# Feed-forward loop rotated: three hidden tiles of the next batch among the output tiles of the batch in front

**Profiler page.** How to read it: one execution, slowest core, us unless ns; L and a number is a source line. 1 busy time by engine, 2 the same in 40 slices (tenths; PEclk the granted TensorE clock), 3 DMA queues, 4 the chain that set the end, 5 groups by cost and what they waited for, 6 DMA issues and landing times. The chain is left out here.

```text
span 1138.4 us, 20012 instructions
## 1 busy us (share of the span) xinstructions
PE 1032.9 (91%) x6208; PEld 731.2 (64%) x6208; DVE 699.6 (61%) x2000; ACT 498.4 (44%) x877; POOL 466.5 (41%) x365
## 2 busy tenths in 40 slices
PE   4898999998988999898899999899777999999998
PEld 3665657666665766666575666667445777777775
DVE  5536745765574586557458555755555677777775
ACT  3233443433344343334434333443331876666665
POOL 4034554564355456435445653544562022222211
PEclk9889999999999999999999999999877999999999
DMA  6423445324444533444443344444522022222111
GB/s 221 97 90 68 109 100 149 92 64 109 129 108 89 149 87 81 108 118 108 97 133 94 94 107 117 107 91 102 157 69 66 9 74 74 74 74 74 57 53 37
DMA packets 64923, 109.19 MB, mean 96 GB/s; under 512 B 12098, under 2 KB 12610, under 8 KB 64708
## 3 DMA queue, kind: packets, MB, share of 16 engines
q1 hardware_dynamic: 64836, 108.06, 35.9%
HBM read 40.39 MB, written 16.78 MB: 50 GB/s over the span
## 5 line engine op out<-in xcount | busy, mean ns | idle before, releaser
L642 DVE CUSTOM_DVE_ANT_0 ps<-ps,causal_add 128x128 f32<-128x128 f32 (+3 forms) x512 | 239.9, 515 | 172.7 <-PE ps L870 168.9
L440 POOL TENSOR_SCALAR_AFFINE_SELECT probs<-probs 128x512 f32<-128x512 f32 x128 | 79.6, 634 | 364.9 <-ACT probs L558 364.9
L558 ACT ACTIVATE probs<-ps 128x512 f32<-128x512 f32 x320 | 181.9, 600 | 90.8 <-PE ps L891 85.3
L870 PE MATMUL ps<-qs 96*128 96x256 f32 (+2 forms) x512 | 149.1, 361 | 15.2 <-DVE rowmax L642 7.7
L891 PE MATMUL ps<-qs 128*128 128x256 f32 (+2 forms) x512 | 149.2, 358 | 10.8 <-ACT probs L558 5.6
L870 PEld LDWEIGHTS ps<-qs 96*128 96x128 f32 x512 | 88.3, 193 | 88.2 <-DVE rowmax L642 66.4
L829 PE MATMUL ps<-xnT,wqT 128*128 128x512 f32 x384 | 125.9, 400 | 5.9 <-DVE wqT L613 3.8
L891 PEld LDWEIGHTS ps<-qs 128*128 128x128 f32 x512 | 89.3, 194 | 56.3 <-ACT probs L558 38.5
L1228 DVE TENSOR_TENSOR hT<-gelu,hT 128x512 fp32r<-128x512 f32 x128 | 103.5, 828 | 35.0 <-ACT hT L1212 34.4
L829 PE MATMUL ps<-cxT,wkT 128*128 128x512 f32 x384 | 117.2, 398 | 0.0
L464 POOL TENSOR_TENSOR probs<-probs 128x1536 f32<-128x1536 f32 x31 | 108.5, 3500 | 20.0 <-PE ps L916 18.1
(11 more groups left out here) (112 smaller groups left out, 1481.8 us busy)
## 6 DMA issues: line engine op xcount, KB each, us to landing
qs<-qk SPq DMA_DIRECT2D x384, 128.0 KB, 2.4
xbuf<-in_x_dram SPq DMA_DIRECT2D x16, 1024.0 KB, 5.4
vc<-in_ctx_dram SPq DMA_DIRECT2D x8, 1024.0 KB, 5.5
x_scratch<-xbuf SPq DMA_DIRECT2D x32, 256.0 KB, 2.5
vc<-x_scratch SPq DMA_DIRECT2D x32, 256.0 KB, 2.7
out_dram<-result SPq DMA_DIRECT2D x32, 256.0 KB, 2.2
probs<-in_L_xattn_Wk_dram SPq DMA_DIRECT2D x1, 1024.0 KB, 7.6
probs<-in_L_xattn_Wq_dram SPq DMA_DIRECT2D x1, 1024.0 KB, 7.3
```

Of the source, the lines that this page charges most:

```text
L440: pool.affine_select(out=view, in_=view, compare_op=ALU.is_ge, fill=0.0, base=0, pattern=[[0, HG], [1, P]], channel_multiplier=-1).then_in ...
L558: nc.scalar.activation(probs[:, u, :], score_ps[u % 2][:, :], ACT.Exp, scale=SCALE).then_inc(exp_done, 1)
L642: return nc.vector.tensor_tensor_reduce(out=ps[:, c0:c1], in0=ps[:, c0:c1], in1=causal_add[:, S - (c1 - c0):S], scale=1.0, scalar=MASKED, ...
L870: return nc.tensor.matmul(ps[:, c0:c1], qs[0:M_ROW, slot, 0, h, qt * P:(qt + 1) * P], qs[0:M_ROW, slot, 1, h, 0:c1 - c0], start=True, stop ...
```

**Starting point.**

| what | before |
|---|---|
| time, median of 3 runs | 1142.76 us (1141.66 to 1143.64) |
| profiled execution | 1140.15 us, span 1138.4 us |
| TensorE busy in the span | 1032.9 us (91%) |
| TensorE busy in 978 to 1010 us, at granted clock 1.00 | 31.31 of 32 us |
| VectorE, ScalarE, GpSimd busy there | 23.63, 22.02, 7.78 us |
| gelu (L1205), mean of one | 689 ns |
| hi of h (L1212) | 626 ns |
| lo of h (L1228, out `hT`) | 828 ns |
| output evacuation (L1283) | 684 ns |
| `y` (L1174) | 1483 ns; idle before all 32: 136.7 us, 116.6 of it released by the output evacuation L1283 |

**Reference program.**

```python
x = x + xattn(_layernorm(x), ctx_1024, ...)
x = x + ffn(_layernorm(x), U1, V1, b1, U2, V2, b2)

def ffn(x, U1, V1, b1, U2, V2, b2):
    P = jnp.einsum('bsd,dr->bsr', x, U1)
    H = jax.nn.gelu(jnp.einsum('bsr,rf->bsf', P, V1) + b1)
    Q = jnp.einsum('bsf,fr->bsr', H, U2)
    return jnp.einsum('bsr,rd->bsd', Q, V2) + b2
```

**Change tried.** Tiles 0, 1 and 2 of `h` of a batch are no longer made at its start. For the first batch they stand behind its `p`; for the others TensorE's order at the end of the step in front becomes o0, o1, h0, o2, h1, o3, h2. The loop of a step starts at tile 3. ScalarE makes gelu 0, gelu 1, hi 0, gelu 2, hi 1 of the next batch behind the hi of `p`. VectorE makes lo 0 behind the evacuation of o2 and ahead of that of o3, and lo 1 behind that of o3. GpSimd and the DMA queue keep their programs.

```diff
@@ -1133,6 +1133,9 @@
 
         T_AT = {12: 0, 13: 1, 14: 2, 15: 3}
 
+        AHEAD = 3
+        H_AFTER = {1: 0, 2: 1, 3: 2}
+
         block = ctx.enter_context(nc.Block())
 
         @block.sync
@@ -1191,31 +1194,44 @@
                 act.wait_ge(gen_ready, use(j, False, "p") + 1)
                 nc.scalar.activation(pT[:, 0, :], bank(j, False, "p")[:, :], ACT.Copy).then_inc(rounded, 1)
 
+            def activated(j, m):
+                tiles = j * NF
+                act.wait_ge(h_ready, tiles + m + 1)
+                if not (isinstance(j, int) and j == 0 and m < RING):
+                    act.wait_ge(h_split, tiles + m + 1 - RING)
+                nc.scalar.activation(gelu[:, m % RING, :], h_ps[m % BANKS][:, :], ACT.Gelu_apprx_tanh,
+                                     bias=b1c[:, m:m + 1]).then_inc(gelu_done, 1)
+
+            def gelu_hi(j, n):
+                tiles = j * NF
+                act.wait_ge(gelu_done, tiles + n + 1)
+                if not (isinstance(j, int) and j == 0 and n < RING):
+                    act.wait_ge(h_used, tiles + n + 1 - RING)
+                nc.scalar.activation(hT[:, n % RING, 0, :], gelu[:, n % RING, :], ACT.Copy).then_inc(h_rounded, 1)
+
+            def ahead(j):
+                for m in range(AHEAD):
+                    activated(j, m)
+                    if m >= 1:
+                        gelu_hi(j, m - 1)
+
             for t in range(NT):
                 tile_hi(None, t)
             p_hi(None)
+            ahead(0)
 
             def step(j, last):
-                tiles = j * NF
-                for m in range(NF + 1):
+                for m in range(AHEAD, NF + 1):
                     if m < NF:
-                        act.wait_ge(h_ready, tiles + m + 1)
-                        if not (isinstance(j, int) and j == 0 and m < RING):
-                            act.wait_ge(h_split, tiles + m + 1 - RING)
-                        nc.scalar.activation(gelu[:, m % RING, :], h_ps[m % BANKS][:, :], ACT.Gelu_apprx_tanh,
-                                             bias=b1c[:, m:m + 1]).then_inc(gelu_done, 1)
-                    if m >= 1:
-                        n = m - 1
-                        act.wait_ge(gelu_done, tiles + n + 1)
-                        if not (isinstance(j, int) and j == 0 and n < RING):
-                            act.wait_ge(h_used, tiles + n + 1 - RING)
-                        nc.scalar.activation(hT[:, n % RING, 0, :], gelu[:, n % RING, :], ACT.Copy).then_inc(h_rounded, 1)
+                        activated(j, m)
+                    gelu_hi(j, m - 1)
                     if not last and m - 1 in T_AT:
                         tile_hi(j, T_AT[m - 1])
-                act.wait_ge(h_used, tiles + NF)
+                act.wait_ge(h_used, j * NF + NF)
                 nc.scalar.activation(qT[:, 0, :], q_ps[:, :], ACT.Copy).then_inc(q_rounded, 1)
                 if not last:
                     p_hi(j)
+                    ahead(j + 1)
 
             step(0, False)
             with act.Fori(1, B - 1) as j:
@@ -1257,11 +1273,16 @@
                 tile_lo(None, t)
             p_lo(None)
 
+            def gelu_lo(j, m):
+                dve.wait_ge(h_rounded, j * NF + m + 1)
+                minus(hT[:, m % RING, 1, :], gelu[:, m % RING, :], hT[:, m % RING, 0, :]).then_inc(h_split, 1)
+
+            for m in range(AHEAD - 1):
+                gelu_lo(0, m)
+
             def step(j, last):
-                tiles = j * NF
-                for m in range(NF):
-                    dve.wait_ge(h_rounded, tiles + m + 1)
-                    minus(hT[:, m % RING, 1, :], gelu[:, m % RING, :], hT[:, m % RING, 0, :]).then_inc(h_split, 1)
+                for m in range(AHEAD - 1, NF):
+                    gelu_lo(j, m)
                     if not last:
                         if 4 <= m < 4 + NT:
                             norm_stats(j, m - 4)
@@ -1281,6 +1302,8 @@
                     dve.wait_ge(gen_ready, use(j, last, ("o", t)) + 1)
                     dve.wait_ge(y_ready, j * NT + t + 1)
                     nc.vector.tensor_tensor(result[:, t, :], bank(j, last, ("o", t))[:, :], y[:, t, :], ALU.add).then_inc(evacuated, 1)
+                    if not last and 2 <= t < AHEAD + 1:
+                        gelu_lo(j + 1, t - 2)
 
             step(0, False)
             with dve.Fori(1, B - 1) as j:
@@ -1316,17 +1339,22 @@
             nc.tensor.matmul(bank(None, False, "b2")[:, :], ones_row[:, :], b2_row[:, :], start=True, stop=True).then_inc(gen_ready, 1)
             for t in range(NT):
                 tile(None, t)
+            def hidden(j, m):
+                if not (isinstance(j, int) and j == 0 and m < BANKS):
+                    pe.wait_ge(gelu_done, j * NF + m + 1 - BANKS)
+                summed(h_ps[m % BANKS], [(v1[:, i, m * P:(m + 1) * P], pT[:, i2, :]) for i, i2 in TERMS]).then_inc(h_ready, 1)
+
             first_product(None)
+            pe.wait_ge(evacuated, use(None, False, "p") + 1)
+            for m in range(AHEAD):
+                hidden(0, m)
 
             def step(j, last):
                 tiles = j * NF
 
-                pe.wait_ge(evacuated, (use(None, False, "p") if isinstance(j, int) and j == 0 else use(j - 1, False, "p")) + 1)
-                for m in range(NF + LAG):
+                for m in range(AHEAD, NF + LAG):
                     if m < NF:
-                        if not (isinstance(j, int) and j == 0 and m < BANKS):
-                            pe.wait_ge(gelu_done, tiles + m + 1 - BANKS)
-                        summed(h_ps[m % BANKS], [(v1[:, i, m * P:(m + 1) * P], pT[:, i2, :]) for i, i2 in TERMS]).then_inc(h_ready, 1)
+                        hidden(j, m)
                     if m >= LAG:
                         n = m - LAG
                         if n == 0 and not (isinstance(j, int) and j == 0):
@@ -1344,6 +1372,10 @@
                 for t in range(NT):
                     ps = claim(j, last, ("o", t))
                     summed(ps, [(qT[:, i, t * P:(t + 1) * P], v2[:, i2, :]) for i, i2 in TERMS]).then_inc(gen_ready, 1)
+                    if not last and t in H_AFTER:
+                        if H_AFTER[t] == 0:
+                            pe.wait_ge(evacuated, use(j, False, "p") + 1)
+                        hidden(j + 1, H_AFTER[t])
 
             step(0, False)
             with pe.Fori(1, B - 1) as j:
```

**Predicted.** The chain from o3's evacuation through y, loads and statistics was taken to set the period: 5.2 + 8.7 + 7.3 + 13.45 = 34.7 us. Six batches add 16.2 us, the last returns about 1: +15, 1158 us, range 1150 to 1163.

**Outcome.** Change in run time: +1.8%.

| | before | after |
|---|---|---|
| time, median (lowest to highest) | 1143.20 us (1141.66 to 1144.79), 6 runs | 1163.66 us (1161.48 to 1167.74), 6 runs |
| profiled execution, span | 1140.15 us, 1138.4 us | 1163.77 us, 1162.1 us |
| TensorE's waits for `hT` lo tiles (L1336 before, L1364 after) | 3.9 us | 13.8 us |
| VectorE's wait for the loads of the next tokens | 6.1 us | 13.6 us |
| lo of h, mean of one | 828 ns | 923 ns |

The ratio is 1.0183, 95% interval 1.0159 to 1.0207: the change makes the kernel slower by 20.5 us.

A forecast was written before the change was run, and what follows sets the result against it.

The forecast's parts named there:

- the 8.7 us from the start of `y` to the first statistics: In each feed-forward batch, the first statistics come 8.7 us after `y` began, the same as before the change.
- `y` would start 2.7 us later: At the batch boundary, `y` starts at 950.8 instead of 948.05, behind lo 0 and the evacuation of o3.
- From the first statistics to the first transpose 7.3 us, and 13.45 us from there to h0: The last two stretches of the 34.7 us period, taken from the timeline before the change.
- TensorE's wait for lo 0 goes, and 0.6 us of slow pace behind it: At q0, the change removes TensorE's 0.54 us wait for lo 0 and perhaps 0.6 us of slow pace behind it.
- Six batches of +2.7 and 1 us back at the end: Batches 1 to 6 add 16.2 us; the last batch, without statistics, gives back about 1 us: +15 us.
- The way to the other side: `y` and loads catch up beside idle VectorE; only removed waits count, 7 x 1.2 us less: 1134 us; faster 0.06.

**Why the prediction was right in its direction and too small.**

Forecast: 1158 us, 15 us slower, range 1150 to 1163. Measured: 1163.66, 20.5 us slower, just above the range. The step that failed is a term of the sum: the 8.7 us from the start of `y` to the first statistics, taken over unchanged, measured 9.18 us. The sum also had no term for falls of the granted clock, 1.1 us in all.

**The main cause was as predicted.** The change puts the evacuation of the last output tile o3 later, on TensorE behind h0 and h1 and on VectorE behind lo 0, and the next batch's chain hangs on it: `y`, the loads, the statistics, the first transpose. `y` started 2.5 us behind the place of o2 before the change and 5.1 us behind the same place after it. With the rotated order of TensorE, ScalarE and VectorE all kept, and only that dependence loosened (`y` waits tile by tile, three of four loads stand ahead of the store of o3), the kernel took 1134.9 us instead of 1163.7: the order of the three engines was not the cost by itself, the chain behind o3 was. These loosenings also take most of `y` out from beside the lo tiles, so this run does not part the late start of `y` from its slower pace; the rows of the changed kernel do: of 3.36 us more in a batch, 2.60 are the later start and 0.47 the stretch behind it. With VectorE's order alone put back (all four outputs evacuated, then lo 0 and lo 1) the kernel took 1157.7 us, so lo 0 ahead of o3 is worth about 6 us. The other 14.5 us stayed with o3 behind h0 and h1 on TensorE: `y` started 3.85 us behind h0 there, still 1.4 later than before the change, and the four took 6.80 us. With TensorE's order alone put back it took 1171.6, since o3 then waited for a lo 0 that came later still. With `y` waiting tile by tile, and nothing else changed, the rotated kernel took 1146.5 us, and the old order with the same edit 1140.2.

**`y` would start 2.7 us later:** right. It started 5.08 us behind h0, 5.2 was forecast.

**From the start of `y` to the first statistics 8.7 us, as before:** this is the term that was mis-sized. It took 9.18 us (958.41 to 967.59), 0.47 more in each of six batches, 2.8 us in all. The four `y` took 6.38 us instead of 5.93, and that is one `y` of the four: singly they took 1.29, 1.28, 1.74 and 1.74 us before, and 1.30, 1.74, 1.74 and 1.73 after. Before the change VectorE stood idle for 2.03 us, until 950.00, while the first two ran; now a lo starts 0.04 us behind the first `y`, and the three others run beside lo tiles throughout. VectorE's lo takes 1.77 us beside `y` and 0.68 alone; a `y` takes 1.27 us alone and 1.73 or 1.74 where a lo was running when it started. VectorE in the timeline of before, with its idle time in front:

```profile
950.00 5.73 DVE L1228 TENSOR_TENSOR hT<-gelu,hT 128x512 fp32r<-128x512 f32 x5 [2.03 <-ACT hT L1212]
```

The lo tiles of after between 958 and 965 us, and then the four `y` of one batch, before and after (durations in ns, min/median/max, then first and last start):

```profile
L1244 DVE TENSOR_TENSOR hT<-gelu,hT x4: 1772/1773/1807, 958.4 to 963.6; 128x512 fp32r<-128x512 f32 x4
```

```profile
L1174 POOL TENSOR_TENSOR y<-vc,b_all x4: 1281/1517/1744, 948.0 to 952.2; 128x512 f32<-128x512 f32 x4
...
L1177 POOL TENSOR_TENSOR y<-vc,b_all x4: 1297/1734/1742, 958.4 to 963.1; 128x512 f32<-128x512 f32 x4
```

The Trainium skill names the mechanism in "GPSIMD Engine Reference", in section 1, "Specifications", in the table of Trainium2 values: GpSimd shares its interfaces to SBUF with VectorE, and an instruction of VectorE with two inputs in SBUF contends for them. By that rule `y` had to slow as more of it came to lie beside lo tiles, and the trace agrees for three of the four: 1.73 or 1.74 us beside them, 1.27 without. The first, which starts just ahead of its lo, took 1.30.

**From the first statistics to the first transpose 7.3 us, and 13.45 us from there to h0:** right in four batches (974.91 - 967.59 = 7.32, and 988.42 - 974.91 = 13.51). In the other two the period was 0.55 us longer, 35.6 instead of 35.07 (931.98 to 939.86, 7.88 us, from the first statistics to the first transpose in one of them). There TensorE's wait of 1.9 us for lo 5 was followed by a granted clock of 0.50, 1.2 GHz, over 3 us. That is 1.1 us in all which the sum did not have. The windows of after, one batch with the fall and one without (PE busy, PEld, DVE, ACT, POOL, then the clock):

```profile
931.00:934.00 3.00, 1.11 (x5) 0.59 (x4) 2.02 (x4) 1.27 (x3) 0.00 (x0) 1.00 0.15 57
934.00:937.00 3.00, 3.00 (x9) 2.31 (x8) 3.00 (x9) 1.21 (x2) 0.29 (x1) 0.50 0.01 3
...
966.00:969.00 3.00, 1.13 (x6) 0.60 (x4) 1.41 (x3) 1.90 (x4) 0.00 (x0) 1.00 0.30 83
969.00:972.00 3.00, 3.00 (x13) 2.46 (x14) 3.00 (x8) 1.21 (x2) 0.00 (x0) 1.00 0.00 0
```

**TensorE's wait for lo 0 goes, and 0.6 us of slow pace behind it:** half right. The wait at q0 went. The slow pace stayed: the next `q` groups stood at 960.31, 962.00, 963.70 and 965.39, 1.7 us apart where 1.4 is the best pace, because the lo tiles took 1.77 us beside `y`. That cost nothing here, as the statistics were the later wait. How much the rotation is able to give shows only where the chain is slack: with the two loosenings the period was 31.11 us, and with `y` by tile alone on the old order, where VectorE waited for no load, it was 31.70, with 1.19 us of wait at q0 in each batch.

**Six batches of +2.7 and 1 us back at the end:** six periods of +3.36 (20.1 us), and 0.7 back. 3.36 is 2.60 for the start of `y`, where 2.7 was forecast, 0.47 for its pace and the loads, about 0.2 as the mean of the clock's falls, and 0.1 of scatter.

**The way to the other side,** that `y` beside an idle VectorE catches up: VectorE was busier beside `y`, not idler (7.22 of the 8 us from 958, against 5.73 of the 8 us from 948 before), and `y` slower.

**What to carry to other kernels.**

Before work of the next round is put in among the last work of this one, look for what the last piece releases: here one evacuation set free GpSimd, the loads and the statistics of a batch, and 2.6 us of delay there came back whole in every batch, while the wait that was removed was off the longer chain. A wait for "all tiles" and a queue whose program has loads behind stores are two such links, and loosening one of them shows the other. When two engines will overlap more than they did, take their durations from the stretch of the trace where they already overlap, not from the mean.

**What the runs showed of the hardware.**

- The 128x512 fp32 subtraction of VectorE with both inputs in SBUF took 0.68 us alone and 1.77 beside GpSimd's addition of the same size, which went from 1.27 to 1.73, but took 1.30 where it started 0.04 us ahead of the subtraction: the slowdown of the two together is well beyond what either mean (0.83 and 1.48 us before) tells.
- A wait of TensorE of 1.9 us for a lo was followed by a granted clock of 0.50 in two of six like batches of the changed kernel, and in the others not; with VectorE's order alone put back it was three of six. With GpSimd's `y` waiting tile by tile the longest wait for a lo was 0.8 us, and the granted clock stayed at 1.00 from 885 to 1140 us. With TensorE's order alone put back a wait was 3.42 us, and the granted clock behind it was 0.50; the matmuls there took 1.49 us for three instead of 0.86, and the stretch from the first statistics to the first transpose 8.77 us instead of 7.32. Why one batch falls and the next doesn't was not tried. The Trainium skill says in "TensorE: Matmul & The Clock Gate", Part 1, that the gate follows how busy TensorE has lately been, and passes either half or all of the pulses; the clocks of 0.50 and 1.00 in the windows above agree.
- Four loads of 256 KB that went out within 2.1 us were all there 5.3 us behind the first; spread over `y`'s pace the last one took 2.6 us.
